# One decoder kernel: loads of later stages moved to the end of the first attention, layer norm begun on a quarter of x, attentions 2 and 3 run as one stream

## What was changed

The layer norm of the first stage is split: statistics and norm of the first quarter of x (8 sequences) come first, those of the rest behind the first two normalised pairs. The weights of the first stage are issued by ScalarE. SyncE issues the first quarter of x, the constant rows of the first attention, the rest of x and the masks. The context is loaded in four parts, one in each of the first four sequences of the first attention; the 24 weight loads of later stages three at a time in its last eight; the constant rows of the other attentions in its last two. `attn1.later` is `cross` and `cross.earlier` is `attn1`, so that the second and the third narrow attention are one stream. Norms between them are taken by halves of x: one at sequence 24 of `attn1`, one at sequences 1 and 2 of `cross`. The operand tiles of `cross` are cleared early in `attn1`, and `attn1` has a store for its values of its own.

```diff
 def attention_scalar(act, nc, m, a, rest_roots=None):
...
             exponentials(a, b, c)
+            if c == 1 and a.later is not None and isinstance(b, int) and b == B - 2 * SLOTS:
+                root_scalar(act, nc, m, m.s, 8, at=FIRST)
+            if c == 2 and a.earlier is not None and isinstance(b, int) and b == 1:
+                root_scalar(act, nc, m, m.s, 9, at=SECOND)
...
+            if q == 0 and rest_roots is not None:
+                rest_roots()
...
 def attention_vector(dve, nc, m, a, link, rest_statistics=None, rest_norms=None):
...
-            if c == 1 and a.measures_context:
+            if c == 1 and a.measures_context and exists(b - SLOTS):
+                context_statistics(b - SLOTS)
+            if c == 3 and a.measures_context and isinstance(b, int) and b >= B - SLOTS:
                 context_statistics(b)
+            if c == 1 and a.later is not None and isinstance(b, int) and b == B - 2 * SLOTS:
+                wait(dve, a.s.measured, B // 2)
+                variances(nc, m, m.s, link, m.stats, at=FIRST)
+            if c == 3 and a.later is not None and isinstance(b, int) and b == B - 2 * SLOTS:
+                norms(nc, m, m.s, link, 8, m.stats, m.rstd, m.shift, at=FIRST)
+            if c == 1 and a.earlier is not None and isinstance(b, int) and b == 1:
+                wait(dve, a.earlier.s.measured, B)
+                variances(nc, m, m.s, link, m.stats, at=SECOND)
+            if c == 1 and a.earlier is not None and isinstance(b, int) and b == 2:
+                norms(nc, m, m.s, link, 9, m.stats, m.rstd, m.shift, at=SECOND)
...
         normalise(a, 0)
         normalise(a, 2)
+        if rest_statistics is not None:
+            rest_statistics()
         values(a, 0)
         normalise(a, 4)
+        if rest_norms is not None:
+            rest_norms()
...
 def attention_sync(sp, m, a, load_context=None, load_experts=None, load_more=None):
...
+        if load_more is not None and isinstance(b, int):
+            load_more(b)
+        if a.later is not None and isinstance(b, int) and b == B - 2 * SLOTS:
+            sp.wait_ge(m.s.zeros, 10)
+            load_ones(a.later)
+        if u % 2 == 1 and place(a, b + AHEAD + 1) and place(a, b + AHEAD + 1)[0].cross:
+            load_context(place(a, b + AHEAD + 1)[1], (u + AHEAD + 1) // 2 % 2)
...
+        attn1.later, cross.earlier = cross, attn1
...
+                def load_more(b):
+                    if b < SLOTS:
+                        sp.dma_start(ctx_view[:, b * per:(b + 1) * per, :],
+                                     io["ctx_1024"][b * per:(b + 1) * per].rearrange("b t c -> t b c"))\
+                            .then_inc(m.s.ctx_in, 16)
+                    if b >= B - 2 * SLOTS:
+                        for dst, src in later_loads[3 * (b - B + 2 * SLOTS):3 * (b - B + 2 * SLOTS) + 3]:
+                            sp.dma_start(dst, src).then_inc(m.s.wide_in, 16)
+                    if b == B - 2:
+                        load_fixed(attn1)
+                    if b == B - 1:
+                        load_fixed(cross)
+
+                load_x(0)
+                load_fixed(attn0)
+                for k in range(1, x_parts):
+                    load_x(k)
+                for dst, src in mask_loads:
+                    sp.dma_start(dst, src).then_inc(m.s.masks, 16)
...
+                sp.wait_ge(m.s.rows_in, 16 * 3)
+                sp.wait_ge(m.s.zeros, 4)
+                attention_sync(sp, m, attn0, load_more=load_more)
                 sp.wait_ge(m.s.rows_in, 16 * 9)
...
-                attention_pool(pool, nc, m, attn1)
-                wait(pool, s3.updated, B)
-                clear(m.k_diag2[:])
+                attention_pool(pool, nc, m, attn1, lambda: clear(m.k_diag2[:]))
+                wait(pool, s3.scores_t, NC * B)
                 attention_pool(pool, nc, m, cross)
...
             def _(act):
-                root_scalar(act, nc, m, m.s, 1)
+                for dst, src in first_loads:
+                    nc.scalar.dma_start(dst, src).then_inc(m.s.weights, 16)
+                root_scalar(act, nc, m, m.s, 1, at=slice(0, per))
```

More of the change, by code:

```diff
@@ L138 @@
 SLOTS = 4
+FIRST, SECOND = slice(0, B // 2), slice(B // 2, B)
 PARTS, PART = 3, 8
@@ L316, in attention_tensor @@
         front(2, 1, 0)
+        pe.wait_ge(m.s.masks, m.masks_in)
         for c in range(NC):
@@ L332, in attention_tensor, with attention_scalar @@
         project_out(a, B - 1)
-def attention_scalar(act, nc, m, a):
+def attention_scalar(act, nc, m, a, rest_roots=None):
     def copy_inputs(a, q):
@@ L406, in attention_scalar, with attention_vector @@
         copy_heads(a, B - 1)
-def attention_vector(dve, nc, m, a):
+def attention_vector(dve, nc, m, a, link, rest_statistics=None, rest_norms=None):
     def normalise(a, q):
@@ L471, in context_statistics @@
     def context_statistics(b):
-        if isinstance(b, int) and b == 0:
-            dve.wait_ge(m.s.ctx_in, 16)
+        dve.wait_ge(m.s.ctx_in, 16 * SLOTS)
         nc.vector.bn_stats(m.cstats[0:L, b, :] if isinstance(b, int) else
@@ L524, in attention_vector, with attention_pool @@
         wait(dve, a.s.measured, B)
-def attention_pool(pool, nc, m, a):
+def attention_pool(pool, nc, m, a, clear_later=None):
     def add_base(a, q):
@@ L561, in body @@
             split_experts(pool, nc, m, m.es, b, u % 2)
+        if clear_later is not None and isinstance(b, int) and b == SLOTS - 1:
+            clear_later()
     if a.earlier is None:
@@ L570, in attention_pool, with attention_sync @@
     over_quads(pool, body)
-def attention_sync(sp, m, a, load_context=None, load_experts=None):
+def attention_sync(sp, m, a, load_context=None, load_experts=None, load_more=None):
     def save(a, places, v):
@@ L611, in body @@
             load_experts(b, u % 2)
-        if u % 2 == 1 and load_context is not None and exists(b + AHEAD + 1):
-            load_context(b + AHEAD + 1, (u + AHEAD + 1) // 2 % 2)
+        if load_more is not None and isinstance(b, int):
[5 more added lines that the diff above has]
+            load_context(place(a, b + AHEAD + 1)[1], (u + AHEAD + 1) // 2 % 2)
         if place(a, b + SLOTS):
@@ L620, in body, with load_ones @@
             save_keys(*place(a, b - 1 + AHEAD), (u - 1 + AHEAD) // 2 % 2)
-    if a.earlier is None:
+    def load_ones(a):
         sp.dma_start(a.k_diag[MAXIMA:128].rearrange("p u c j t -> p (u c j t)").bitcast(F32), a.ones)\
             .then_inc(m.s.ones, 16)
-        if load_context is not None:
-            load_context(0, 0)
-            load_context(2, 1)
+    if a.earlier is None:
+        load_ones(a)
         for p in range(2):
@@ L630, in attention_sync @@
             save_keys(a, 2 * p, p)
-            if load_context is not None:
-                load_context(4 + 2 * p, p)
             load_rows(a, 2 * p, 2 * p)
@@ L861, in body @@
                 copy_heads(b - 1, 1 - u, XC - 1)
-    root_scalar(act, nc, m, m.s, 2, L)
+    root_scalar(act, nc, m, m.s, 3, L)
     for g in range(4):
@@ L867, in wide_scalar @@
                       float(XD) ** -0.5).then_inc(s.weights_saved, 1)
-    root_scalar(act, nc, m, m.s, 3)
+    root_scalar(act, nc, m, m.s, 4)
     for g in range(4):
@@ L873, in wide_scalar @@
         if g == 1:
-            root_scalar(act, nc, m, m.s, 4)
+            root_scalar(act, nc, m, m.s, 5)
     copy_inputs(0, 0)
@@ L1785, in __call__, with inverse_root @@
         self.dve.wait_ge(self.semaphore, self.count)
-def inverse_root(nc, m, s, link, n, value, out, p):
+def inverse_root(nc, m, s, link, n, value, out, p, at=slice(0, B)):
     dve = link.dve
     dve.wait_ge(s.rooted, n)
[L1792 to L1796, removed]
@@ L1799, in norm_vector @@
-def norm_vector(nc, m, s, link, n, stats, rstd, shift, p=128):
[L1801 to L1810, removed]
+    t0, r0 = m.t0[0:p, at], m.r0[0:p, at]
@@ new lines, in inverse_root, with variances @@
+    link(nc.vector.reciprocal(r0, m.root[0:p, at]))
+    link(nc.vector.tensor_tensor(t0, r0, r0, ALU.mult))
+    link(nc.vector.tensor_tensor(t0, t0, value, ALU.mult))
+    link(nc.vector.tensor_scalar(t0, t0, -0.5, 1.5, ALU.mult, ALU.add))
+    link(nc.vector.tensor_tensor(out, r0, t0, ALU.mult))
+def variances(nc, m, s, link, stats, p=128, at=slice(0, B)):
+    st, t0, t1, var = stats[0:p, at], m.t0[0:p, at], m.t1[0:p, at], m.var[0:p, at]
+    link(nc.vector.tensor_tensor(t0, st[:, :, 1], st[:, :, 4], ALU.subtract))
+    link(nc.vector.tensor_tensor(t0, t0, t0, ALU.mult))
+    link(nc.vector.tensor_tensor(t1, st[:, :, 2], st[:, :, 5], ALU.add))
+    link(nc.vector.tensor_scalar(t1, t1, 1.0 / C, None, ALU.mult))
+    link(nc.vector.scalar_tensor_tensor(var, t0, 0.25, t1, ALU.mult, ALU.add))
+    nc.vector.tensor_scalar(m.vare[0:p, at], var, EPS, None, ALU.add).then_inc(s.to_root, 1)
@@ new lines, in norms @@
+def norms(nc, m, s, link, n, stats, rstd, shift, p=128, at=slice(0, B)):
+    st, t0 = stats[0:p, at], m.t0[0:p, at]
```

(81 more changed lines are left out.)

## The computation

```python
x = x + _L0_attn_ref(_layernorm(x, axis=-1), ...)    # 16 heads of 8, causal with a linear bias
x = x + _L0_xattn_ref(ctx_1024, _layernorm(x, axis=-1), ...)   # 16 heads of 64, keys from ctx and x
x = x + _L0_ffn_ref(_layernorm(x, axis=-1), ...)     # quantised feed-forward, 128 -> 384 -> 128
x = x + _L1_attn_ref(_layernorm(x, axis=-1), ...)    # 16 heads of 8, causal, plus one global key
x = x + _L1_xattn_ref(_layernorm(x, axis=-1), ctx_1024, ...)   # 16 heads of 8, keys from ctx
x = x + _L1_ffn_ref(_layernorm(x, axis=-1), ...)     # mixture of 64 experts, 6 of them per token
return x

def _layernorm(x, axis=-1, eps=1e-05):
    m = jnp.mean(x, axis=axis, keepdims=True)
    v = jnp.var(x, axis=axis, keepdims=True)
    return (x - m) / jnp.sqrt(v + eps)
```

## Where the time went without the edit

| what | value |
|---|---|
| profiled execution, own time | 2430.3 us |
| its span | 2428.1 us |
| PE / DVE / ACT / POOL busy | 86% / 67% / 57% / 39% |
| chain that ended last, by engine | PE 65%, SPq 10%, issue 8%, POOL 7%, DVE 5%, DMA 3% |
| first 52.00 us | PE busy 7.18 us, DMA share 0.92, 215 GB/s |
| 1530.00 to 1592.00 us | PE busy 33.43 us, granted clock 0.67, DMA share 0.30 |

### Its profile

One profiled execution on the slowest core, in us unless ns is written; L12 is line 12 of the kernel. 1 busy time (PEld: TensorE's weight loads), 2 busy tenths in 40 slices (PEclk: granted clock), 3 DMA queues, 4 the chain that ended last, 5 costly groups with the idle time before them and its releaser, 6 DMA issues.

```text
span 2428.1 us, 52087 instructions
## 1 busy us (share of the span) xinstructions
PE 2094.7 (86%) x15969; PEld 1778.5 (73%) x15969; DVE 1616.3 (67%) x3689; ACT 1389.3 (57%) x3390; POOL 942.8 (39%) x1093
## 2 busy tenths in 40 slices
PE   1899989999999999981058999588877999999998
PEld 0678779999999999940056887466666777777776
DVE  2566657667666676678974666356646777777775
ACT  0455557777777777755423555355544555555554
POOL 1111124444444444405311111233324656556655
PEclk7899979999999999996577999788878999999999
DMA  8444300000000000000004443244433434333433
GB/s 202 132 125 123 103 1 2 0 0 0 0 0 0 0 0 0 1 1 0 0 16 122 124 123 115 57 141 142 145 88 93 120 121 123 124 118 121 122 120 104
DMA packets 217781, 177.77 MB, mean 73 GB/s; under 512 B 35971, under 2 KB 184515, under 8 KB 217539
## 3 DMA queue, kind: packets, MB, share of 16 engines
q1 hardware_dynamic: 217659, 176.31, 24.6%
HBM read 133.77 MB, written 43.15 MB: 73 GB/s over the span
## 4 chain that ended last, share of the span: by engine, by line
PE 65%; SPq 10%; issue 8%; POOL 7%; DVE 5%; DMA 3%; ACT 2%; POOLq 0%; DVEq 0%; ACTq 0%
POOL h_lo L1725 6%; PE bank L720 5%; PE bank L721 5%; PE bank L722 5%; PE bank L714 5%; PE bank L765 5%; PE bank L743 5%; PE bank L239 4%; PE bank L1444 4%; PE bank L1445 4%; PE bank L1446 4%; SPq L602 4%; PE bank L250 3%; PE bank L237 3%; PE bank L221 2%
## 5 line engine op out<-in xcount | busy, mean ns | idle before, releaser
L1725 POOL TENSOR_TENSOR h_lo<-h,h_hi 128x512 fp32r<-128x512 f32 x264 | 340.8, 1291 | 244.8 <-ACT h_hi L1545 244.7
L430 DVE TENSOR_REDUCE nm<-bank 128x4 f32<-128x512 f32 (+1 forms) x384 | 237.9, 621 | 276.0 <-PE bank L221 273.1
L983 POOL TENSOR_TENSOR pw<-ew,rw 128x410 f32<-128x410 f32 x256 | 223.2, 872 | 372.3 <-DVE rw L905 372.3
L364 ACT ACTIVATE pt<-bank 128x512 f32<-128x512 f32 (+1 forms) x384 | 228.5, 596 | 227.7 <-PE bank L239 223.6
L239 PE MATMUL bank<-q_pack,k_diag 128*128 128x128 f32 (+1 forms) x1536 | 266.8, 300 | 33.7 <-DMA q_pack<-nmt 33.7
L1538 ACT ACTIVATE sl<-bank 128x512 f32<-128x512 f32 x264 | 157.9, 598 | 240.8 <-PE bank L1446 239.4
L1666 DVE TENSOR_TENSOR bank<-bank,sl 128x512 f32<-128x512 f32 x264 | 184.2, 698 | 149.9 <-PE bank L1446 121.2
L239 PEld LDWEIGHTS bank<-q_pack,k_diag 128*128 128x128 f32 (+1 forms) x1536 | 215.1, 188 | 65.6 <-issue 30.8
L909 DVE TENSOR_TENSOR pwt_lo<-bank,pwt_hi 128x512 fp32r<-128x512 f32 x256 | 177.1, 692 | 78.9 <-ACT pwt_hi L837 78.8
L828 ACT ACTIVATE ew<-bank,nmax 128x205 f32<-128x205 f32 x512 | 217.7, 434 | 1.1 <-DVE nmax L897 0.9
L221 PE MATMUL bank<-k_diag,q_pack 128*128 128x512 f32 (+1 forms) x384 | 209.5, 550 | 9.5 <-DMA k_diag<-k_rows 7.6
(11 more groups left out here) (273 smaller groups left out, 5815.0 us busy)
## 6 DMA issues: line engine op xcount, KB each, us to landing
share_b<-share_rows SPq DMA_DIRECT2D x256, 256.0 KB, 3.2
q_pack<-q_rows SPq DMA_DIRECT2D x96, 256.0 KB, 3.1
k_diag<-k_rows SPq DMA_DIRECT2D x256, 64.0 KB, 2.6
q_rows<-q_hi SPq DMA_DIRECT2D x96, 128.0 KB, 2.1
k_rows<-k_hi SPq DMA_DIRECT2D x96, 128.0 KB, 2.1
raw<-in_experts SPq DMA_DIRECT2D x33, 192.0 KB, 2.5
q_rows<-q_lo SPq DMA_DIRECT2D x48, 128.0 KB, 2.1
k_rows<-k_lo SPq DMA_DIRECT2D x48, 128.0 KB, 2.1
```

Source lines behind the costliest of these rows:

```text
L364: nc.scalar.activation(m.pt[0:a.keys, c, :, :].rearrange("p h t -> p (h t)"), m.flip[c % 2][0:a.keys, :], ACT.Exp).then_inc(s.exped.semaph ...
L430: nc.vector.tensor_reduce(m.nm[:, u % 2, :].rearrange("p (h c) -> p c h", c=NC)[:, c, :], m.score[c % 2][:, 0:HC * a.columns].rearrange("p ...
L1725: nc.gpsimd.tensor_tensor(m.h_lo[:, k % 3, :], m.h[:, (k + u) % 2, :], m.h_hi[:, k % 3, :].bitcast(F32), ALU.subtract).then_inc(s.los, 1)
```

## Timing with the edit

The kernel now needs 2.6% less time.

| | before | after |
|---|---|---|
| median of 4 executions, us | 2432.51 (2428.45 to 2438.88) | 2369.3 (2366.11 to 2372.92) |
| profiled execution, own time and span, us | 2430.3, 2428.1 | 2372.92, 2370.7 |

The ratio is 0.9738, with a 95% interval of 0.9708 to 0.9769: faster by 63.2 us between the medians (the kernel before ran once more beside the changed one, so its median is not that of the first table), 57.4 us between the two traced spans.

What follows compares the result with a forecast made beforehand. Narrow attentions were taken as bound by TensorE or SyncE's queue, with gains only where TensorE waits for transfers not yet issued. Terms -33 - 42 + 3 + 5 = -67 us gave about 2361 us, range 2345 to 2380.

Steps and rivals of the forecast that it cites:

- both places of the gain: The start and attentions 2 to 3, where TensorE waits for transfers SyncE has not issued: 33 and 42 us removed.
- The later loads: Sequences 24 to 31 of the first attention: moved loads stand in SyncE's queue, little slack, four largest in 24 and 25; +5 us.
- The start: First attention's first transfer: SyncE waits for the keys alone, issuing at about 17.5 us instead of 50.87; -33 us.
- the early norm: Start: first pair's keys come some 5 us sooner, as 24 sequences' statistics leave their path.
- The join: Attentions 2 to 3: one stream puts their maxima loads four sequences of 7.4 us apart, 42 us sooner.
- the norms: Attentions 2 to 3: two norms inside the stream and their square roots on ScalarE give back some 3 us.
- the last four sequences would take the rest: End of first attention: its last four sequences load no rows, so the rest of the later loads should fit.
- The way it could have ended slower: Later loads hold SyncE 34 us in the attention and the merged stream gives back 42 us: 2440 us; chance of slower 0.02.

## Review

### Why the prediction was right, and where its terms were off

The prediction was 2361 us, 67 us less than before; the medians lie 63.2 us apart and the traced spans 57.4. The direction and both places of the gain were right. The later loads were priced too low, and one cost was not in the sum. SyncE loads the row maxima of each sequence by one transfer, so the start times of these transfers mark how far each trace has come; the terms below are read from them.

**Main cause.** The kernel is faster because SyncE's transfers for the narrow attentions no longer wait behind other things at two places: at the start behind loads that nobody needs yet, and at the join of attentions 2 and 3 behind drain, norm and fill. With the later loads put back in front the kernel took 2400.56 us and its first save (the first transfer of queries to DRAM) moved from 17.61 to 49.34 us; with attentions 2 and 3 apart again it took 2398.55 us and the step between them, from the maxima of sequence 28 of attention 2 to those of sequence 0 of attention 3, went from 31.5 to 71.8 us; the change takes 2369.3 us.

**The start, forecast -33 us.** SyncE was to wait for the first keys alone, ready at about 17.5 us. The first save, of the queries, stands at 17.61 us, 33.6 us earlier; it waits for the low parts of the queries (17.59 us), and those of the keys are ready at 18.31 us. The maxima of the first sequence come 36.7 us earlier, since the rows also land sooner behind an empty queue: the last save of the first pair's keys took 5.40 us to land before, 2.63 us after. The forecast took the early norm as 5 us. Against the kernel before it is 4.3 us (keys ready at 22.59 and 18.31 us, low parts of the queries at 21.87 and 17.59), so some 29 of the 33.6 us are the loads' place, an estimate from these rows. With statistics and norm of all of x first, in two steps, the first save stood 8.2 us later and the kernel took 2378.61 us; that kernel has a second set of small operations on its path, which the kernel before had not, so it shows that the lead of the first pair is kept, and not the size of this term.

**The join, forecast -42 us and +3 for the norms.** In one stream sequence 28 of attention 2 and sequence 0 of attention 3 were to be four sequences of 7.4 us apart. The step between their maxima shrank by 39.9 us (71.4 to 31.5): the four sequences take 7.9 us each. From there to the end of attention 3 2.5 us are lost (the lead goes from 60.5 to 58.0 us), the size that was put on the norms. The first four sequences of attention 3, where the second norm stands, take 30.3 us instead of 27.2; no run shows that it is the norm.

**The later loads, forecast +5 us, measured +9.** This step of the forecast was sized too small and its reason was half right. It held SyncE's little slack and the four largest loads to be the cost. In the trace the load of maxima behind them is issued 4.6 us late (14.1 us after the last instead of 9.5) and takes 6.2 us from issue to use. But with ScalarE issuing the same 24 loads SyncE was on time, the maxima then needed 9.7 us, and the kernel took 2371.29 us; with the large loads one to a sequence it took 2370.5. The transfers themselves, in the same DMA engines, delay a small transfer that TensorE waits for: the DMA share goes from 0.42 to 1.24 in that stretch. Behind the wait TensorE also ran at a granted clock of 0.50 in the window of 240 to 248 us. The Trainium skill, page DMA: Bandwidth & Descriptors, section Issuing engines are not separate DMA queues, has transfers of different issuing engines run on the same 16 DMA engines and interleave; the run with ScalarE as issuer agrees (9.7 us, DMA share 1.24). That the last four sequences would take the rest held: from sequence 28 to 31 it is 17.3 us after and 17.1 before.

**What was not in the sum: +8 us.** The forecast counted the clearing of attention 3's tile as something that only left the gap. It moved into a stage in which TensorE is full, and there it holds VectorE: the cast of the maxima took 3.37 us beside the clearing of 4.26 us and 0.17 us otherwise, TensorE waited 3.00 us and then ran below full clock (0.81 in 1306 to 1320 us), and sequences 4 to 8 took 38.3 us instead of 30.1. With the same clearing in 16 pieces the cast took at most 0.37 us and these sequences took 30.3 us. The hold could be seen in the kernel before, where the clearing stands in the gap between the attentions:

```profile
1541.70 4.26 POOL L2143 MEMSET k_diag<- 128x4992 f32 x1 [14.11 <-DVE x L462]
...
1542.73 3.27 DVE L1805 TENSOR_SCALAR t<-t 128x32 f32<-128x32 f32 x1
```

This small operation of the norm took 0.18 us at 13.03 us of the same trace. Beside the clearing it took 3.27 us, and ended 0.04 us after it.

The Trainium skill, page SBUF — State Buffer, section Who interferes with whom, says that VectorE and GpSimd share one port pair under an exclusive lock, and that a VectorE instruction with at most one SBUF input outside the two-port modes does not contend. The trace agrees for the reduction from PSUM, which began 0.19 us after the clearing did and took its usual 0.69 us. The cast has one SBUF input and was held until the clearing ended, so by this page it ran in a two-port mode; no trace shows the mode.

**The balance.** Start -36.7, later loads +8.7 (36.0 to 27.3), end of attention 1, wide attention and feed-forward +1.7 (27.3 to 25.6), first four sequences of attention 2 -2.6, clearing +8.1 (28.2 to 20.1), the rest of attention 2 -0.5, join -39.9, attention 3 +2.5, last stage +0.6, and +0.7 between sequences 0 and 25 of attention 1: together -57.4 us, the difference of the spans. The small terms between are not explained by a run. Executions of one kernel lie up to 16 us apart, so the medians' 63.2 us and the spans' 57.4 us are no contradiction; the interval of the ratio is 56 to 71 us. That the forecast of 67 us lies only 4 us from the medians is in part luck: of its terms the start was 4 us too small and the later loads 4 us too cheap, which cancel, and by the traces the sum is 10 us too large, most of it the clearing.

**The way it could have ended slower.** It needed the later loads to hold SyncE for 34 us inside the attention as well. They held it for 0.4 to 1.5 us each there, and the whole cost was 9 us; in front of the attention the first of them alone had held it for 10.01 us. A queue that is not yet full may be the reason, which no run shows. The forecast put 2440 us on this way, but its own terms add up to 2428 - 33 + 3 + 34 = 2432 us when the join gives nothing.

### What to carry to other kernels

Find the queue that issues the first transfer of a stage and see what stands in front of it; loads of later stages belong behind it. Slack in the issuing queue is not enough for the place that they get: neither another issuing engine nor one large load to a sequence took the cost away here. A stretch in which the DMA engines are idle may be the better place; no run here tried one. When two stages are joined, everything that used to be done in the gap now runs beside a full stage: price it by what it holds up there, not by its own engine's idle time. A long clearing on GpSimd is better cut in pieces when VectorE copies between SBUF tiles at the same time: the trace of such a kernel lost none of the 8 us, though the gain in its total time is within the scatter of the runs.

### What the runs showed of the hardware that was not expected

- A cast of 128x16 elements by VectorE, 0.17 us by itself, took 3.37 us beside a memset of GpSimd that wrote another tile, and 0.37 us at most beside pieces of about 0.31 us (1.26 us for four).
- A load of maxima, 2.0 to 2.2 us from issue to landing in an undisturbed stretch, took 9.7 us from issue to use behind three loads of 0.5 MB that another engine had issued.
- A wait of 3.0 us of TensorE cost 8 us in all and one of 8.4 us cost 9: after each, matmuls ran at the lower level of its clock for some microseconds (mean granted clock 0.81 in the 14 us behind the first, 0.50 in the 8 us window in which the second ended). In the runs here the length of the wait was a poor measure of its price.
